# Decoder layer on one core: ScalarE quantises the second group of x and both halves of h for three row tiles, with the order of calls made anew

## The chip, the cores and the metric

The kernel runs on one core of a Trainium2 chip. The metric is the device time of one execution in microseconds; the time before is a median of 151.63 us over 3 runs (151.56 to 151.91). The profile is of one execution of its own.

## The reference

One decoder layer with the norms behind the residual sums, for x of 8 x 56 rows of 256 in float32:

```python
x = _layernorm(x + attn(x, Wqkv, Wproj))                   # causal, 16 heads of 16
x = _layernorm(x + xattn(x, ctx_2048, itok, W_kvc, ...))   # 16 heads, keys at qs - 8 .. qs of 1500
x = _layernorm(x + ffn(x, w1, g1, w2, g2, w3, g3))

def _act_quant(x):
    scale = 127.0 / jnp.clip(jnp.max(jnp.abs(x), axis=-1, keepdims=True), 0.0001, None)
    return jnp.clip(jnp.round(x * scale), -128, 127) / scale
def _linear_bit(x, w, g):                                  # ternary weights
    return jnp.einsum('bsd,od->bso', _act_quant(_rmsnorm(x, g)), _ternary_quant(w))
h = jax.nn.silu(_linear_bit(x, w1, g1)) * _linear_bit(x, w2, g2)     # 1024 wide
ffn = _linear_bit(h, w3, g3)
```

What matters here is that the input of the feed-forward part is quantised twice, once with the gains g1 and once with g2 (the two "groups" of x), and that h, 1024 wide, is quantised before the last product. All token ids are below 128, so the cross attention looks only at a window of 128 keys.

## The kernel before

All five engines have a queue of their own, written out by hand as a list of calls, and the queues meet only in semaphores. An engine takes its calls strictly in the order of its list. The order of each list is therefore what sets when things happen; the change rewrites the lists.

The 448 rows are four row tiles of 112 (two batch entries each), index t = 0 to 3. There are three parts.

- Self attention, eight half tiles: on TensorE `scores`, `prob_turn` (transposes), `values`, `attn_turn` and `project`; on VectorE `soft`, `turned_prob`, `normalise`, `attn_turned`, `add1` (residual and statistics) and `norm1`; on ScalarE `exp_s`. Between them lie `unit(0)` to `unit(10)`, which prepare the weights of the cross attention, and `sum_w`, `tanh_w`, `arctanh` on ScalarE and `round_w` on VectorE, which make the ternary weights.
- Cross attention: `latent_turn`, `latent` and 24 `query` calls on TensorE give the queries (`take_turned`, `take_latent` and `take_nope` on ScalarE, `rotate` and `add_rope` on VectorE, a second `add_rope` on GpSimd). Then 16 steps k (batch entry k // 2, half of the heads k % 2): `xscores(k)` on TensorE, `xmaxima(k)` on VectorE, `xexp(k)` on ScalarE (four exponentials with sums), `xrecip(k)` on VectorE, `xnormal(k)` on GpSimd, `xturn(k)` on TensorE, `xturned(k)` on ScalarE, `xvalues(k)` on TensorE, and for each pair `take_context` on ScalarE; the last pair is taken in two halves, `take_context_half(0)` and `(1)`. `context_out(t, 0)` and `(t, 1)` give the output rows of tile t.
- Feed-forward, per tile t, halves k = 2t and 2t + 1 of h: `add2`, `stats2`, `gain_x`, `quant_x`, `worth_x` on VectorE, `root(1, t)` on GpSimd, `turn_x(t)` on TensorE, `take_x(t)` on ScalarE, `up(k)` on TensorE, `gate(k)` on ScalarE (tanh for k < 4, Silu from 4 on, with a table load in `silu_table`), `hidden(k)` on VectorE, `square_h(k)` on ScalarE, `gain_h(k)`, `eps_h(t)` and `root_h(t)` on GpSimd, `largest(k)`, `max_h(t)`, `quant_h(t)`, `worth_h(t)` on VectorE, `scale_h(k)`, `turn_h(k)` on TensorE, `take_h(k)` on ScalarE, `down(t)` on TensorE, `add3`, `stats3`, `norm3` on VectorE. `scale_x2(t)` on ScalarE writes the normalised x that `add3(t)` adds.

The first tiles of the feed-forward part lie between the last steps of the cross attention. `quant_x(t)` computes two factors (L1430) and writes both groups (L1432), both on VectorE. `scale_h(k)` multiplies one half of h by its factor and adds the rounding constant; VectorE does it for the even k (L1490) and ScalarE for the odd ones (L1070). Everything that `turn_h` and `turn_x` transpose waits for these. `hqt`, the transposed h, is one buffer, so `take_h` of a tile waits for `down` of the tile before. Only one PSUM bank serves `turn_x` and the even `turn_h`.

The diff touches `turn_x` and `turn_h` on TensorE, `scale_h` and a new `quant_x` on ScalarE, `quant_x`, `scale_h` and `worth_h` on VectorE, and the order of calls on all four compute engines.

## Time and profile before

| | before |
|---|---|
| median of 3 runs | 151.63 us (151.56 to 151.91) |
| the profiled execution | 151.42 us |
| its span, first to last instruction | 149.5 us |
| mean granted clock of TensorE | 0.948 of full |
| TensorE, VectorE, ScalarE, GpSimd busy | 130.5, 112.4, 102.5, 71.4 us |
| moved by DMA | 12.94 MB |

Times in the rows below are microseconds from the span's start. "Busy" of TensorE is not the same as TensorE at its peak, since matmuls are pipelined and their ends are modelled. Of a group with idle time before it, the profile names the instruction that ended the wait.

### The profile page before, as it was taken

Reading aid. Unit: us, or ns where it says so; the run is one execution under the profiler, and the core shown is the slowest. Engines: PE = TensorE matmul, PEld = TensorE weight load, DVE = VectorE, ACT = ScalarE, POOL = GpSimd, SP = SyncE. Lnnn points to the kernel's source line nnn. Section 1 sums busy time; section 2 is a strip of 40 time slices with the busy share of each in tenths; the row PEclk is TensorE's granted clock in tenths of the full one; section 3 lists DMA queues with packets and bytes.
Section 4 is the critical chain, followed back from the end, with each engine's and each line's share of the span. In section 5 each row is a group of like instructions: output and inputs, shape, how many; then the busy total and the mean of one; then the engine's idle time right before and its main releaser. Section 6 shows DMA issues by size and latency. Waiting matters only on the chain.

```text
span 149.5 us, 2954 instructions
## 1 busy us (share of the span) xinstructions
PE 130.5 (87%) x951; PEld 94.5 (63%) x951; DVE 112.4 (75%) x370; ACT 102.5 (69%) x279; POOL 71.4 (48%) x76
## 2 busy tenths in 40 slices
PE   6999999999999998999978999999999982895520
PEld 2346875865877966787866977785775561564410
DVE  4065767789399966364799889888999999689970
ACT  0334663346643995999999969999888776569400
POOL 8200397013995322525072683478466624594230
PEclk9999999999999999999999999999999999559855
DMA  4999999999300000000000000000000000000013
GB/s 144 341 356 357 241 436 304 274 410 327 98 4 0 2 0 4 0 0 0 0 2 4 0 4 0 0 4 0 0 2 0 4 0 0 2 0 0 2 39 97
DMA packets 5409, 12.94 MB, mean 87 GB/s; under 512 B 1661, under 2 KB 3294, under 8 KB 4750
## 3 DMA queue, kind: packets, MB, share of 16 engines
q1 hardware_dynamic: 5102, 12.19, 24.9%
q10 hardware_dynamic: 288, 0.52, 1.1%
q8 instruction: 9, 0.15, 0.4%
q14 instruction: 10, 0.08, 0.2%
HBM read 12.25 MB, written 0.46 MB: 85 GB/s over the span
## 4 chain that ended last, share of the span: by engine, by line
PE 47%; DVE 26%; ACT 12%; issue 8%; DMA 2%; POOL 1%; SPq 0%; DVEq 0%; ACTq 0%; POOLq 0%
PE banks L319 8%; PE banks L625 6%; PE banks L470 5%; ACT lower L1119 5%; PE banks L460 4%; PE banks L493 4%; DVE big L1390 3%; PE banks L374 3%; PE banks L383 3%; PE banks L346 2%; PE banks L640 2%; DMA lower<-in_wqk 2%; ACT w_t L966 2%; DVE lower L1382 2%; PE banks L431 2%
## 5 line engine op out<-in xcount | busy, mean ns | idle before, releaser
L1119 ACT ACTIVATE lower<-lower,xmin 112x128 f32<-112x128 f32 x64 | 24.7, 390 | 1.9 <-DVE xmin L1560 1.9
L1879 POOL TENSOR_TENSOR lower<-lower,xrec 112x512 f32<-112x512 f32 x16 | 17.3, 1082 | 17.7 <-DVE xrec L1568 17.6
L933 ACT ACTIVATE lower<-banks 128x448 f32<-128x448 f32 (+3 forms) x38 | 18.3, 485 | 10.3 <-PE banks L374 3.9
L1560 DVE CUSTOM_DVE_ANT_0 lower<-banks,xmask 112x128 f32<-112x128 f32 x64 | 14.7, 285 | 5.4 <-PE banks L625 5.2
L1826 POOL TENSOR_TENSOR rstd<-veps,mhalf 112x1 f32<-112x1 f32 (+1 forms) x12 | 9.0, 750 | 18.5 <-DVE veps L1308 15.6
L625 PE MATMUL banks<-ka,big 128*112 128x128 f32 x128 | 17.1, 276 | 0.9 <-DVE big L1390 0.9
L625 PEld LDWEIGHTS banks<-ka,big 128*112 128x112 f32 x128 | 15.3, 177 | 2.5 <-issue 2.3
L319 PE MATMUL banks<-cst,lower 112*128 112x112 f32 (+1 forms) x104 | 15.2, 270 | 1.3 <-POOL lower L1879 0.9
L1842 POOL TENSOR_TENSOR big<-lower 64x448 f32<-64x448 f32 x8 | 10.8, 1347 | 10.8 <-DVE lower L1382 10.7
L470 PE MATMUL banks<-wvo,lower 128*112 128x256 f32 x64 | 15.1, 381 | 0.1
L319 PEld LDWEIGHTS banks<-cst,lower 112*128 112x128 f32 (+1 forms) x104 | 11.4, 140 | 5.8 <-issue 4.7
L1851 POOL TENSOR_TENSOR stage<-stage,g_b 112x512 f32<-112x512 f32 x8 | 11.0, 1378 | 7.5 <-DVE stage L1462 7.5
L1382 DVE TENSOR_TENSOR lower<-banks,cst 128x448 f32<-128x448 f32 x16 | 9.7, 620 | 4.1 <-PE banks L460 4.0
L470 PEld LDWEIGHTS banks<-wvo,lower 128*112 128x112 f32 x64 | 11.0, 177 | 2.4 <-issue 0.4
L1119 ACT ACTIVATION_READ_ACCUMULATOR lower<-lower,xmin 112x1 f32 x64 | 12.2, 190 | 0.0
L933 ACT ACTIVATE big<-banks 64x448 f32<-64x448 f32 x16 | 8.6, 536 | 4.3 <-PE banks L460 4.1
L319 PE MATMUL banks<-ident,stage 112*128 112x112 f16 x48 | 5.1, 243 | 6.9 <-DVE stage L1432 3.6
L493 PE MATMUL banks<-lower,stage 128*112 128x512 bf16 x32 | 10.0, 447 | 0.0
L319 PEld LDWEIGHTS banks<-ident,stage 112*128 112x128 f16 x48 | 3.5, 114 | 10.1 <-issue 7.0
L640 PE MATMUL banks<-lower,vx 128*64 128x224 f32 x64 | 9.5, 375 | 0.0
L1036 ACT ACTIVATE stage<-banks 128x448 bf16<-128x448 int16 x12 | 6.3, 540 | 3.4 <-PE banks L319 2.8
L1027 ACT ACTIVATE lower<-lower 128x448 f32<-128x448 f32 x8 | 4.5, 573 | 5.4 <-PE banks L319 3.5
(149 smaller groups left out, 302.6 us busy)
## 6 DMA issues: line engine op xcount, KB each, us to landing
stage<-in_w_o SPq DMA_DIRECT2D x1, 2048.0 KB, 14.6
stage<-in_w SPq DMA_DIRECT2D x2, 1024.0 KB, 18.5
stage<-in_w_ukuv SPq DMA_DIRECT2D x2, 512.0 KB, 7.7
kv_t<-in_kv_win SPq DMA_DIRECT2D x1, 1024.0 KB, 8.3
kv_n<-in_w SPq DMA_DIRECT2D x1, 1024.0 KB, 23.2
stage<-in_w_uq SPq DMA_DIRECT2D x1, 768.0 KB, 6.3
lower<-in_x_t ACTq DMA_DIRECT2D x2, 256.0 KB, 3.6
lower<-in_wqk SPq DMA_DIRECT2D x2, 256.0 KB, 4.1
```

The costliest lines, as they stand in the source:

```text
L319: return nc.tensor.transpose(dst, src, eye)
L470: last = mm(bank[7][0:R, 0:E], ctxt[:, p, t * R:(t + 1) * R], wvo[:, p, :], start=(p == 0), stop=(p == XP - 1))
L493: last = mm(bank[up_banks(k)[g]][0:R, :], xqt[:, t % 2, g, c, :], wt[g][:, c, hf * 512:(hf + 1) * 512], start=(c == 0), stop=(c == EC - 1))
L625: last = mm(o[0:R, i * WIN:(i + 1) * WIN], qf[:, b // BH, 4 * hf + i, b % BH, :, :].rearrange("p q s -> p (q s)"), ka[:, b, :], start=True ...
L640: last = mm(bank[2][a * XC:(a + 1) * XC, hf * 4 * S:(hf + 1) * 4 * S], vx[:, b, :], xpt[:, k % 2, :, a * S:(a + 1) * S], start=True, stop= ...
L933: return nc.scalar.activation(dst, src, ACT.Copy, scale=scale)
L1119: last = nc.scalar.activation(xprob[:, k % 4, i, :], xprob[:, k % 4, i, :], ACT.Exp, bias=xmin[:, k % 4, i:i + 1], scale=-1.0, accum_out=x ...
L1382: nc.vector.tensor_tensor(rot[:, n % 2, kind - 1, :, :, :], o, (qcos, qsin)[kind - 1], ALU.mult).then_inc(s_qi, 1)
L1560: last = nc.vector.tensor_tensor_reduce(xprob[:, k % 4, i, :], bank[4 + k % 2][0:R, i * WIN:(i + 1) * WIN], xmask[:, k // 2, :], 1.0, -2.0 ...
L1842: g.tensor_tensor(qf[XC:P, n // 4, 2 * (n % 4):2 * (n % 4) + 2, :, 1, :], r[:, 0, :, :, :], r[:, 1, :, :, :], ALU.add).then_inc(s_qf, 1)
L1851: g.tensor_tensor(hg[:, t % 2, k % 2, 0:512], hraw[:, t % 2, cols], g3b[:, cols], ALU.mult).then_inc(s_hg, 1)
L1879: g.tensor_tensor(xprob[:, k % 4, :, :], xprob[:, k % 4, :, :], xrec[:, k % 3, :].unsqueeze(2).broadcast_to([R, 4, WIN]), ALU.mult).then_i ...
```

## The change

ScalarE gets a `quant_x(t)` that quantises the second group of x for tiles 0, 1 and 2; VectorE keeps the two factors and the first group (and both groups of tile 3). `scale_h` on ScalarE takes either half; it is called for both halves of tiles 0 to 2, while for tile 3 VectorE keeps the even one. The counters `s_xq` and `s_hq` become one semaphore for each tile and group, `s_fx` tells ScalarE that the factors are there, and `worth_h` waits for `s_rr3`. And the calls of the four compute engines are put into a new order; no call of the taken path is added to or dropped from the lists apart from those above, and the DMA queue is unchanged.

```diff
-                    pe.wait_ge(s_xq, 2 * t + g + 1)
+                    pe.wait_ge(s_xq[t][g], 1)
...
-                pe.wait_ge(s_hq[hf], t + 1)
+                pe.wait_ge(s_hq[t][hf], 1)
...
+            def quant_x(t):                                     # ScalarE
+                act.wait_ge(s_fx, t + 1)
+                nc.scalar.activation(xg[:, t % 2, 1, :], xg[:, t % 2, 1, :], ACT.Copy, bias=QMAGIC, scale=fs[:, t, 9:10]).then_inc(s_xq[t][1], 1)
...
             def scale_h(k):                                     # ScalarE
-                t = k // 2
+                t, hf = k // 2, k % 2
...
-                nc.scalar.activation(hg[:, t % 2, 1, 0:512], hg[:, t % 2, 1, 0:512], ACT.Copy, bias=QMAGIC, scale=fs[:, t, 26:27]).then_inc(s_hq[1], 1)
+                nc.scalar.activation(hg[:, t % 2, hf, 0:512], hg[:, t % 2, hf, 0:512], ACT.Copy, bias=QMAGIC, scale=fs[:, t, 26:27]).then_inc(s_hq[t][hf], 1)
...
-                link(nc.vector.tensor_scalar(f[:, 8:10], f[:, 6:8], QMAX, rstd[:, 1, t, 1:2], ALU.mult, ALU.min))
-                for g in range(2):
-                    nc.vector.tensor_scalar(xg[:, t % 2, g, :], xg[:, t % 2, g, :], f[:, 8 + g:9 + g], QMAGIC, ALU.mult, ALU.add).then_inc(s_xq, 1)
+                nc.vector.tensor_scalar(f[:, 8:10], f[:, 6:8], QMAX, rstd[:, 1, t, 1:2], ALU.mult, ALU.min).then_inc(s_fx, 1)
+                v.wait_ge(s_fx, t + 1)
+                for g in range(1 if t in SCALAR_X else 2):
+                    nc.vector.tensor_scalar(xg[:, t % 2, g, :], xg[:, t % 2, g, :], f[:, 8 + g:9 + g], QMAGIC, ALU.mult, ALU.add).then_inc(s_xq[t][g], 1)
...
             def worth_h(t):
+                v.wait_ge(s_rr3, t + 1)
...
+SCALAR_X = (0, 1, 2)
+SCALAR_H = (0, 1, 2)
```

The new lists, from the feed-forward part's tile 2 on (before and after, one engine a line, waits left out):

```
VectorE before: hidden(2) worth_h(0) scale_h(0) add2(2) xrecip(15) stats2(2) gain_x(2) hidden(3) quant_x(2) worth_x(2) largest(2) max_h(1) largest(3) quant_h(1) worth_h(1) add2(3) stats2(3) gain_x(3) quant_x(3) hidden(4) worth_x(3) hidden(5) scale_h(2) round_w(5) largest(4) ...
VectorE after:  worth_h(0) hidden(2) add2(2) quant_h(0) xrecip(15) stats2(2) gain_x(2) hidden(3) largest(2) quant_x(2) max_h(1) worth_x(2) largest(3) quant_h(1) add2(3) stats2(3) gain_x(3) quant_x(3) round_w(5) hidden(4) worth_x(3) hidden(5) worth_h(1) largest(4) ...
ScalarE before: xexp(15) scale_h(1) xturned(14) take_context(6) gate(3) take_context_half(0) square_h(2) xturned(15) square_h(3) take_context_half(1) take_x(2) tanh_w(5) silu_table gate(4) gate(5) scale_x2(2) scale_h(3) take_x(3) square_h(4) take_h(0) gate(6) ...
ScalarE after:  xexp(15) scale_x2(1) xturned(14) take_context(6) gate(3) take_context_half(0) square_h(2) xturned(15) scale_h(1) square_h(3) take_context_half(1) quant_x(2) tanh_w(5) scale_h(0) scale_h(3) take_x(2) silu_table scale_h(2) gate(4) take_x(3) gate(5) square_h(4) take_h(0) gate(6) ...
TensorE before: xvalues(15) turn_x(2) context_out(3, 1) up(4) up(5) turn_x(3) turn_h(0) up(6) turn_h(1) turn_h(2) up(7) turn_h(3) down(0) turn_h(4) down(1) turn_h(5) down(2) ...
TensorE after:  xvalues(15) context_out(3, 1) turn_x(2) up(4) up(5) turn_x(3) turn_h(0) up(6) turn_h(1) up(7) turn_h(2) turn_h(3) down(0) down(1) turn_h(4) turn_h(5) down(2) ...
```

Earlier in the lists: on TensorE `unit(0)` comes before `scores(1)`, `project(3)` and `query(9)` before `xscores(0)`, `up(2)` after `context_out(2, 0)`. On VectorE `add_rope(2)` and `norm1(3)` come before `xmaxima(0)` and `xrecip(0)` before `add_rope(3)`. On ScalarE `sum_w(5)` comes before `take_turned(1)`, `arctanh` after `xexp(8)` instead of before `xturned(5)`, `tanh_w(3)` after `scale_x2(0)`, which comes after `xturned(6)`. On GpSimd `xnormal(4)` comes before the two `add_rope(4)`, `(5)`, `root(1, 0)` before `xnormal(7)`, and `root_h(2)` after `gain_h(6)`.

## Rows read from the trace of the kernel before

**Rows 1.** The page, busy time of each engine, its share of the span and instructions.
```profile
PE 130.5 (87%) x951; PEld 94.5 (63%) x951; DVE 112.4 (75%) x370; ACT 102.5 (69%) x279; POOL 71.4 (48%) x76
```
**Rows 2.** Windows: busy us of each engine in a stretch, granted clock, DMA.
```profile
60.00:80.00 20.00, 19.07 (x141) 15.32 (x139) 13.39 (x68) 19.85 (x65) 8.67 (x8) 1.00 0.00 0
80.00:100.00 20.00, 19.43 (x132) 15.70 (x131) 17.82 (x83) 18.79 (x66) 11.20 (x10) 1.00 0.01 2
100.00:110.00 10.00, 10.00 (x68) 6.69 (x67) 8.72 (x33) 9.35 (x33) 6.54 (x8) 1.00 0.00 1
110.00:120.00 10.00, 9.31 (x53) 5.64 (x51) 9.40 (x27) 7.86 (x24) 6.64 (x7) 1.00 0.01 2
```
**Rows 3.** The chain that ended last: start, us, engine, tile and line.
```profile
102.66 0.86 PE banks L493 x4
...
107.27 0.55 PE banks L319 x4
...
112.63 0.22 DVE fs L1495
...
126.41 0.36 DVE stage L1432
...
128.57 1.71 PE banks L493 x4
...
133.11 1.39 PE banks L511 x8
...
145.33 0.41 DVE stage L1313
```
**Rows 4.** Groups of VectorE by shape: busy us, mean ns, idle before.
```profile
L1432 DVE TENSOR_SCALAR stage<-stage,fs 112x256 f32<-112x256 f32 x8 | 3.4, 471 | 0.1
...
L1490 DVE TENSOR_SCALAR stage<-stage,fs 112x512 f32<-112x512 f32 x4 | 3.1, 781 | 0.1
```
**Rows 5.** Groups of ScalarE by shape.
```profile
L1070 ACT ACTIVATE stage<-stage,fs 112x512 f32<-112x512 f32 x4 | 2.9, 715 | 1.2 <-DVE fs L1484 1.2
...
L1065 ACT ACTIVATE xn<-res,rstd 112x256 f32<-112x256 f32 x4 | 2.0, 504 | 0.0
```
**Rows 6.** Timeline of VectorE and GpSimd, 112 to 129 us: start, us.
```profile
112.55 1.27 POOL L1851 TENSOR_TENSOR stage<-stage,g_b 112x512 f32<-112x512 f32 x1 [0.63 <-DVE stage L1462]
...
112.88 1.22 DVE L1490 TENSOR_SCALAR stage<-stage,fs 112x512 f32<-112x512 f32 x1
...
114.02 0.41 DVE L1412 TENSOR_TENSOR res<-banks,x 112x256 f32<-112x256 f32 x1
...
118.63 1.28 POOL L1851 TENSOR_TENSOR stage<-stage,g_b 112x512 f32<-112x512 f32 x1 [1.37 <-DVE stage L1462]
118.72 1.59 DVE L1432 TENSOR_SCALAR stage<-stage,fs 112x256 f32<-112x256 f32 x2
...
123.17 0.42 DVE L1412 TENSOR_TENSOR res<-banks,x 112x256 f32<-112x256 f32 x1
...
128.64 0.48 DVE L1490 TENSOR_SCALAR stage<-stage,fs 112x512 f32<-112x512 f32 x1
```
**Rows 7.** Timeline of TensorE and ScalarE, 119 to 127 us.
```profile
119.41 0.36 ACT L933 ACTIVATE lower<-banks 128x224 f32<-128x224 f32 x1
...
120.20 0.45 PE L319 MATMUL banks<-ident,stage 112*128 112x112 f16 x4 [0.84 <-DVE stage L1432]
...
120.48 1.94 PE L470 MATMUL banks<-wvo,lower 128*112 128x256 f32 x8
...
126.90 0.48 PE L319 MATMUL banks<-ident,stage 112*128 112x112 f16 x4 [2.76 <-DVE stage L1432]
```
**Rows 8.** Timeline of ScalarE, 59 to 84 us.
```profile
59.84 0.40 ACT L1119 ACTIVATE lower<-lower,xmin 112x128 f32<-112x128 f32 x1 [1.89 <-DVE xmin L1560]
...
83.92 1.28 ACT L1031 ACT_TABLE_LOAD   x1
```
**Rows 9.** Windows of 1 us around the fall of the granted clock, columns as in rows 2.
```profile
126.00:127.00 1.00, 0.10 (x2) 0.13 (x2) 0.93 (x5) 0.00 (x0) 0.25 (x1) 1.00 0.00 0
...
128.00:129.00 1.00, 0.98 (x6) 0.78 (x7) 1.00 (x4) 0.96 (x3) 0.28 (x1) 0.50 0.03 8
...
134.00:135.00 1.00, 0.49 (x4) 0.24 (x2) 0.83 (x4) 0.54 (x3) 1.00 (x2) 0.99 0.00 0
```

## Prediction before the run

> **What bounds the kernel now.** I read the page first, for the busy time of each engine [rows 1]. TensorE is busy 130.5 of 149.5 us, VectorE 112.4, ScalarE 102.5. That is an average over stages, so the next view is the windows [rows 2]. In them the reader should see a kernel with two halves. From 60 to 120 us ScalarE has almost no idle time (0.15, 1.21, 0.65 and 2.14 us in the four stretches, 4.15 in all), and TensorE has hardly more. VectorE has 6.6 us free in 60 to 80 and 2.2 in 80 to 100, then 1.3 and 0.6. The chain that ended last [rows 3] says the same in order of time: up to 107.8 us it runs on TensorE, then on ScalarE and VectorE; from 111 to 126.8 us it is VectorE almost without a break; from 126.9 to 134.5 it is mostly TensorE, and from there to the end mostly VectorE. So a cut on VectorE is worth little before 107 us and something between 111 and 127.
>
> In the timeline of that stretch [rows 6] add2(2) starts at 114.02 us straight behind scale_h(0), which took 1.22 us, and add2(3) at 123.17, though context_out(3, 1), whose result it adds, ended at 122.42 (120.48 and 1.94) [rows 7]. TensorE waited 0.84 us for the quantised x of tile 2 before it, and 2.76 us for that of tile 3, at 126.90 [rows 7].
>
> **The change, part by part.**
>
> 1. *VectorE sheds work.* Three second-group quantisations at a mean of 0.47 us are 1.4 us; scale_h(0), (2), (4) are 1.22, 0.48 and the third of the four of mean 0.781, together 2.6 us [rows 4, 6]. In sum 4.0 us. The pair of tile 2 took 1.59 us against a mean of 0.94 for two, and scale_h(0) took 1.22 against 0.48 for scale_h(2); the long ones lay beside a GpSimd multiply (112.55 to 113.82 and 118.63 to 119.91) [rows 6]. The Trainium skill, "SBUF — State Buffer", section "Who interferes with whom", states that a VectorE tensor_scalar in its two-port mode and a GpSimd instruction exclude each other for a whole instruction. The trace agrees (1.22 beside one, 0.48 without); by the rule the relief is 4.0 us, as the rows sum it; by the undisturbed prices it would be 3 × 0.3 and 3 × 0.48, 2.3 us.
>
> 2. *ScalarE takes it on.* A quantisation of 112x256 isn't in the trace on ScalarE. The nearest row, a 112x256 copy with a scale from a tile, has a mean of 0.504 us; scale_h on ScalarE has 0.715 [rows 5]. I take 0.50 (bounds 0.40 and 0.70). So ScalarE gains 3 × 0.50 + 3 × 0.715, 3.6 us. Two of the quantisations, 1.0 us, fall into the stretch with 4.15 us of idle; the other 2.6 us fall behind 119.8 us. The Trainium skill, "ScalarE: Activation LUTs", section "Rules for kernel authors", sends multiplies and adds to VectorE, not ScalarE; the rows agree for one instruction alone (0.48 against 0.715), and that side of it is the slower rival below.
>
> 3. *New semaphores.* s_fx takes the place of the in-engine wait on the two factors; the others only split counters. VectorE waited for that result before as well. Nothing: the wait was there, bounds 0 and 0.1 us for each tile. worth_h gets a wait on a GpSimd root that has passed: nothing.
>
> 4. *The order up to 60 us.* PE's projection of tile 3, query(9), add_rope(2) and norm1(3) now all come before xmaxima(0), and add_rope(3) stands behind xrecip(0), which waits for xexp(0), which waits for take_turned(1). By following the queues with the row durations I get xexp(1), the start of the full ScalarE stretch, about 1.0 us later than 59.84 [rows 8]; bounds 0 (it had waited 1.89 us there, so it was not ScalarE's own work that set it) and 1.7. sum_w(5) is pulled to before that stretch, which costs nothing, since ScalarE has 1.89 us free there.
>
> 5. *The order from 60 to 119.8 us.* Same work on TensorE. ScalarE: start 1.0 later, 1.0 us more work, so 2.0 of 4.15 us of idle are used up, and 2.15 are left for waits. scale_h(1) stays inside the stretch, arctanh with its two table loads of 1.28 us [rows 8] moves from before xturned(5) to behind xexp(8), tanh_w(3) moves two exponentials back. In my walk ScalarE has no idle from xexp(1) to xturned(6) and little after, and TensorE waits about 1 us for xturn(7), behind GpSimd's root(1, 0), but gains as much because xturn(4) no longer waits for it. What is queued behind a late xturned is the next xvalues, then take_context and context_out. Drift of the last half context copy, 119.41 before [rows 7]: 0.3 us later, bounds 0 and 1.5.
>
> 6. *context_out(3, 1) ahead of turn_x(2).* It had to wait behind turn_x(2) until 120.48, while its last input was copied at 119.77 (119.41 and 0.36) [rows 7]. It can now start at 119.8: gain 0.7 us. Bounds 0 (the copy comes late, part 5) and 0.7. The cover for the removed scale_h(0): hidden(2), add2(2) and hidden(3) move up by 0.5 to 0.8 us on VectorE, but the copy can't move up, since TensorE's own queue ends xvalues(15) at 119.3. So most of the 1.22 us is not cashed.
>
> 7. *add2(3) follows at once.* worth_h(1), two small steps, is moved behind hidden(5), and one quantisation is off VectorE, so add2(3) isn't at 123.17 but as context_out(3, 1) ends: gain 0.7 us, bounds 0.3 and 0.75 (122.42 against 123.17). With part 6 turn_x(3) goes from 126.90 to 125.5.
>
> 8. *From turn_x(3) to the end.* scale_h(2) and (4) leave VectorE, round_w(5) comes ahead of hidden(4), and ScalarE does quant_x(2), tanh_w(5), scale_h(0), scale_h(3), take_x(2), the Silu table load and scale_h(2) in one row before gate(4): 0.5 + 1.1 + 0.7 + 0.7 + 0.5 + 1.5 + 0.7, 5.7 us from 119.8, so gate(4) starts at 125.5 and doesn't end before 126.2. hidden(4) is then ready only some 0.6 us earlier than before (126.94), but up(6) waits on take_x(3) too and goes from 128.57 [rows 3] to about 127.1. After that each tile's scale_h on ScalarE costs 0.7 where VectorE needed 0.5 to 0.9, and add3(0), quant_h(3) and scale_h(6) come 1.5 to 2 us earlier. Net 0.2 us more gain, bounds -0.8 and +0.6.
>
> **The sum.** +0.3 (part 5), -0.7 (6), -0.7 (7), -0.2 (8) = -1.3 us. Against the profiled execution's 151.42 us (1.9 outside its span of 149.5) that is 150.1; the median of the runs shown is 151.63, 0.2 above, so I say 150.3.
>
> **Rivals.**
>
> *The clock doesn't fall (gain 2.5 to 3).* After the 2.76 us without a matmul the granted clock went from 1.00 to 0.50, from 2.4 to 1.2 GHz, and came back at 134 us; in between up(6) took 1.71 us, down(0) 1.39 [rows 3, 9]. An up stage at the full clock took 0.86 us [rows 3], so the two cost 0.85 us each more, down(0) an estimated 0.35 and the turns between them 0.4: 2.5 us, of which half reaches the end, since the GpSimd multiplies of h lie beside them. In the new order that gap is cut into three of about 1.3, 1.1 and 0.5 us, so it can stay at full: -1.3 - 1.2 = -2.5, 149.1 us. Against it: the total idle time before up(6) is hardly less. The Trainium skill, "TensorE: Matmul & The Clock Gate", section "Part 1: The HAM clock gate", states that the clock halves after idling and returns after sustained work; the trace agrees (0.50 behind the gap), and by that rule a stretch whose work is not broken off stays at 2.4 GHz, which would make it 149.1 us.
>
> *ScalarE becomes the bound (slower).* Place: the stretch from xexp(1) to the last half context copy. If the 4.15 us of idle before are real waits that stay, the 1.0 us later start and the 1.0 us of added work come on top: the copy ends at 121.8 instead of 119.77. context_out(3, 1) then starts 1.3 us later than before, add2(3) 0.6 later, and the 5.7 us row in front of gate(4) makes that about 0.9: 152.5 us. It decides once the copy ends later than about 121.2 us. For it speaks that ScalarE's share in 60 to 100 us is 97% [rows 2]; against it that its waits there end on TensorE and VectorE, and these are relieved.
>
> *The gains and losses cancel (no change).* Part 5 at 1.3 to 1.6 us: 151.5 us. A shift of the whole order that is caught again by the full TensorE queue gives the same.
>
> **How the numbers follow.** My forecast, faster with the clock fallen as before: 0.45, its own range 149.6 to 151.2. Clock stays up: 0.21. ScalarE bound: 0.26. Cancel: 0.08. 0.2% (0.3 us) is about what a measurement of this kernel can tell from no change. So faster 0.66, same 0.08, slower 0.26. The range must reach into both rivals: below to 148.6 (the clock's case with its upper bound of part 8), above to 152.4 (the slower case less a little); each leaves out about 1 in 10.
>
> **What would show it.** Right: xexp(1) at 60.3 to 61.5 us; ScalarE idle in 60 to 120 us under 3 us; context_out(3, 1) before turn_x(2) and starting within 0.3 us of the end of the half context copy, at 119.8 to 120.5; add2(3) within 0.1 us of its end, at 121.6 to 122.3; TensorE's wait before turn_x(3) under 1.5 us instead of 2.76; VectorE busy 108 to 109 us, ScalarE 106; the new ScalarE quantisation at 0.50. Wrong: a half context copy later than 121.2 us, an xexp(1) more than 1.7 us late, or a new wait of VectorE on ScalarE's gate(4) or (5) longer than 0.5 us. The walk of parts 4 and 5 is the weakest step: it chains some two hundred calls with undisturbed durations, and an order that waits at one more place than I saw loses the whole gain.

## The result and the profile after

The changed kernel takes 147.59 us (median of 6 runs, 146.36 to 150.46) against 151.88 us for the kernel before on the same chip (6 runs, 151.56 to 153.23): a ratio of 0.971 with a 95% interval of 0.968 to 0.975. Two later comparisons on other chips gave 0.975 [0.971, 0.978] and 0.976 [0.970, 0.982]. So the change is worth 3.6 to 4.4 us by the ratios, where I had forecast 1.3 and a range down to 148.6 us. Ratios leave disturbed executions out (those over 1.5% above the fastest of the same kernel), so that a ratio and the quotient of two medians can differ, most in e4, where 3 of 12 executions are left, and in e6, where 3 of 6 are. The profiled execution of the changed kernel, 150.46 us, is a long one because its first scores start 2.8 us late.

That last point needs care before any time of the two traces is set beside the other. These rows are from the kernel before and stand nowhere above: the first projection, the first matmul of scores(0), one of TensorE's waits in the middle, and GpSimd's gain_h(4) and (5) in the tail.

```profile
4.73 6.28 PE L374 MATMUL banks<-lower 128*128 128x448 f32 x16 [0.37 <-DMA lower<-in_wqk]
11.48 0.29 PE L398 MATMUL banks<-causal,big 64*64 64x224 bf16 x4 [0.47 <-DVE big L1328]
78.15 0.57 PE L319 MATMUL banks<-cst,lower 112*128 112x112 f32 x4 [0.91 <-POOL lower L1879]
128.72 3.35 POOL L1851 TENSOR_TENSOR stage<-stage,g_b 112x512 f32<-112x512 f32 x2 [2.47 <-DVE stage L1462]
```

And these from the timeline of the changed kernel, of TensorE, ScalarE, VectorE and GpSimd in order of time, answering to [rows 6 to 8]:

```profile
4.95 8.88 PE L375 MATMUL banks<-lower 128*128 128x448 f32 x16 [0.59 <-DMA lower<-in_wqk]
14.30 0.29 PE L399 MATMUL banks<-causal,big 64*64 64x224 bf16 x4 [0.47 <-DVE big L1341]
...
62.73 0.40 ACT L1124 ACTIVATE lower<-lower,xmin 112x128 f32<-112x128 f32 x1 [1.76 <-DVE xmin L1577]
...
120.44 0.60 PE L643 MATMUL banks<-lower,vx 128*64 128x224 f32 x4
...
121.08 0.36 ACT L932 ACTIVATE lower<-banks 128x224 f32<-128x224 f32 x1
121.49 1.98 PE L471 MATMUL banks<-wvo,lower 128*112 128x256 f32 x8 [0.46 <-ACT lower L932]
...
123.79 0.42 DVE L1425 TENSOR_TENSOR res<-banks,x 112x256 f32<-112x256 f32 x1
...
125.21 1.91 PE L494 MATMUL banks<-lower,stage 128*112 128x512 bf16 x8 [1.53 <-ACT stage L1035]
...
127.52 0.45 PE L320 MATMUL banks<-ident,stage 112*128 112x112 f16 x4 [0.41 <-DVE stage L1446]
...
128.89 1.07 PE L494 MATMUL banks<-lower,stage 128*112 128x512 bf16 x4
...
131.44 1.04 PE L512 MATMUL banks<-w_t,stage 128*112 128x256 bf16 x8
...
135.74 0.36 PE L320 MATMUL banks<-ident,stage 112*128 112x112 f16 x4 [1.14 <-ACT stage L1074]
...
139.96 1.93 PE L512 MATMUL banks<-w_t,stage 128*112 128x256 bf16 x8 [0.41 <-ACT stage L1035]
...
143.20 1.26 DVE L1326 TENSOR_SCALAR stage<-stage,mv,rstd 112x256 f32<-112x256 f32 x3
```

The first column is the time from the span's start, which holds the first projection: its weights land at nearly the same time (the first matmul on them starts at 4.73 before and 4.95 here), but its 16 matmuls take 6.28 us before and 8.88 here. The profile has the granted clock at 1.00 in both, so the cause stays open. scores(0) stands at 11.48 before and at 14.30 here, and anywhere from 11.41 to 13.68 in the experiments. So I subtract it everywhere. Below, "at 113.2" means 113.2 us behind the first scores of the same execution. Read in that way the first exponentials of xexp(1) are at 48.43 (before 48.36), xvalues(15) at 106.14 (107.28), context_out(3, 1) at 107.19 (109.00), turn_x(3) at 113.22 (115.42), down(0) at 117.14 (121.42), down(3) at 125.66 (129.77), and the last norms at 128.90 (133.00). The 4.1 us are made in two places: 1.1 up to xvalues(15), and 3.1 between there and down(0). Behind down(0) 0.2 are lost again, with down(2) and down(3) at half the clock, where before it was down(3) alone.

The busy times of the changed kernel's page, as [rows 1]:

```profile
PE 132.1 (89%) x951; PEld 94.7 (64%) x951; DVE 108.0 (73%) x364; ACT 105.0 (71%) x285; POOL 69.6 (47%) x76
```

Its windows, with the columns of [rows 2]: the first two moved by 2.8 us to cover the same work as there, the others in the tail:

```profile
62.80:82.80 20.00, 20.00 (x148) 16.14 (x148) 11.68 (x70) 19.89 (x69) 7.77 (x7) 1.00 0.00 1
82.80:102.80 20.00, 19.41 (x127) 15.46 (x127) 17.32 (x76) 18.86 (x60) 9.45 (x8) 1.00 0.01 2
...
130.00:132.00 2.00, 2.00 (x22) 1.50 (x19) 1.74 (x5) 2.00 (x6) 1.64 (x3) 1.00 0.00 0
...
136.00:138.00 2.00, 1.63 (x12) 1.38 (x11) 1.86 (x7) 1.88 (x5) 0.72 (x2) 0.63 0.00 0
```

Its groups by shape, answering to [rows 4, 5]:

```profile
L1074 ACT ACTIVATE stage<-stage,fs 112x512 f32<-112x512 f32 x7 | 4.9, 713 | 0.4 <-DVE fs L1498 0.4
...
L1446 DVE TENSOR_SCALAR stage<-stage,fs 112x256 f32<-112x256 f32 x5 | 1.7, 352 | 0.1
L1046 ACT ACTIVATE stage<-stage,fs 112x256 f32<-112x256 f32 x3 | 1.5, 505 | 0.4 <-DVE fs L1443 0.4
L1504 DVE TENSOR_SCALAR stage<-stage,fs 112x512 f32<-112x512 f32 x1 | 0.5, 487 | 0.0
```

TensorE is now busy without a break in the first window (19.07 before), the clock is still at 1.00 (2.4 GHz) where it had been 0.50 (1.2 GHz), and it falls later, in the last two down stages. VectorE's quantisation has a mean of 0.352 us, not 0.471, though the instruction is the same.

### The profile page after: what moved, and what is told of

Its sections match the earlier page's. It is cut to its first block, busy times and chain, and to the rows that moved or that the text cites. A ratio compares the mean times of both kernels' runs of the same rounds, so it can differ in the third digit from the quotient of the medians.

```text
span 148.6 us, 2958 instructions
## 1 busy us (share of the span) xinstructions
PE 132.1 (89%) x951; PEld 94.7 (64%) x951; DVE 108.0 (73%) x364; ACT 105.0 (71%) x285; POOL 69.6 (47%) x76
## 4 chain that ended last, share of the span: by engine, by line
PE 57%; DVE 27%; issue 6%; POOL 3%; DMA 3%; ACT 0%; SPq 0%; DVEq 0%; POOLq 0%
PE banks L461 9%; PE banks L320 9%; PE banks L628 8%; PE banks L375 4%; PE banks L471 4%; PE banks L643 3%; PE banks L417 3%; PE banks L384 3%; PE banks L359 3%; DMA lower<-in_wqk 3%; PE banks L347 2%; DVE big L1403 2%; PE banks L403 2%; PE banks L432 2%; DVE lower L1395 2%
## 5 line engine op out<-in xcount | busy, mean ns | idle before, releaser
L320 PE MATMUL banks<-cst,lower 112*128 112x112 f32 (+1 forms) x104 | 15.8, 272 | 0.6 <-POOL lower L1890 0.6
L1862 POOL TENSOR_TENSOR stage<-stage,g_b 112x512 f32<-112x512 f32 x8 | 10.1, 1270 | 4.0 <-PE banks L320 2.8
L494 PE MATMUL banks<-lower,stage 128*112 128x512 bf16 x32 | 8.2, 385 | 1.5 <-ACT stage L1035 1.5
L375 PE MATMUL banks<-lower 128*128 128x448 f32 x16 | 8.9, 725 | 0.6 <-DMA lower<-in_wqk 0.6
L1341 DVE TENSOR_SCALAR big<-banks,cst 128x448 f32<-128x448 f32 x4 | 2.5, 678 | 7.8 <-PE banks L375 7.8
L461 PE MATMUL banks<-lower,wqr 96*128 96x224 f32 x32 | 7.7, 363 | 0.1
```

The lines of the kernel that those rows point to most:

```text
L320: return nc.tensor.transpose(dst, src, eye)
L375: last = mm(bank[QK_BANK[m]][:, 0:N], wqk_t[:, c, m * P:(m + 1) * P], xt[:, c, :, 0:S], start=(c == 0), stop=(c == EC - 1))
L461: last = mm(o[:, j * HN:(j + 1) * HN], w, qct[:, f * HN:(f + 1) * HN], start=True, stop=True)
```

## The experiments

Each line below is one profiled execution; the columns are the starts behind the first scores, and the time and ratio are those of the timed runs. The last column is the start of the last norms. turn_h(4) stands ahead of down(1) in the old list and behind it in the new one.

| kernel | median, ratio to before [95%] | xvalues(15) | turn_x(3) | down(0) | turn_h(4) | last norms |
|---|---|---|---|---|---|---|
| before | 151.45 to 151.94 on five chips | 107.28 | 115.42 | 121.42 | 124.53 | 133.00 |
| changed | 147.59, 0.971 [0.968, 0.975] | 106.14 | 113.22 | 117.14 | 121.44 | 128.90 |
| e1 before, clock held to down(0) | 151.70, 1.000 [0.996, 1.004] | 107.30 | 115.42 | 119.98 | 124.21 | 132.82 |
| e2 new front | 151.50, 1.001 [0.997, 1.005] | 107.30 | 115.42 | 120.80 | 124.50 | 132.32 |
| e3 order alone | 149.88, 0.988 [0.984, 0.992] | 106.41 | 114.80 | 118.73 | 123.21 | 131.02 |
| e4 moved work alone | 151.84, 0.990 [0.984, 0.996] | 107.99 | 115.32 | 121.38 | 125.59 | 133.18 |
| e5 swap undone | 147.97, 0.974 [0.969, 0.978] | 106.15 | 113.91 | 119.31 | 122.93 | 129.18 |
| e6 before, xnormal(4) early | 151.99, 0.990 [0.984, 0.995] | 106.51 | 114.64 | 120.71 | 123.82 | 131.65 |
| e7 before, two swaps | 151.76, 0.996 [0.992, 1.000] | 107.31 | 114.95 | 120.60 | 124.27 | 132.11 |
| e8 changed, clock held | 146.47, 0.967 [0.964, 0.969] | 106.15 | 113.23 | 117.16 | 121.46 | 127.71 |
| e9 moved work, new tail | 148.82, 0.981 [0.976, 0.986] | 107.95 | 114.76 | 118.68 | 122.97 | 130.43 |
| e10 only scale_h moved | 148.06, 0.977 [0.974, 0.980] | 106.40 | 113.74 | 117.67 | 121.96 | 128.71 |
| e11 only quant_x moved | 150.31, 0.993 [0.990, 0.996] | 106.15 | 114.28 | 118.20 | 122.69 | 130.51 |
| e12 xnormal(4) late again | 147.60, 0.969 [0.964, 0.973] | 106.26 | 113.34 | 117.26 | 121.56 | 128.62 |
| e13 scale_h(0) back | 147.77, 0.979 [0.974, 0.984] | 106.15 | 113.76 | 117.68 | 121.97 | 129.43 |
| e14 scale_h(2), (4) back | 149.18, 0.985 [0.981, 0.989] | 106.15 | 113.76 | 117.69 | 122.17 | 129.99 |
| e15 changed again | 147.52, 0.975 [0.971, 0.978] | 106.24 | 113.32 | 117.25 | 121.55 | 129.01 |
| e16 moved work, clock held to down(0) | 151.56, 0.998 [0.995, 1.001] | 107.98 | 115.31 | 119.66 | 124.34 | 133.62 |
| e17 as e8, beside e18 | 147.24, 0.966 [0.960, 0.971] | 106.15 | 113.29 | 117.21 | 121.51 | 127.76 |
| e18 changed, third time | 148.23, 0.976 [0.970, 0.982] | 106.15 | 113.22 | 117.15 | 121.44 | 128.29 |

The columns up to turn_h(4) repeat within 0.12 us where the list is the same. The last one does not: the clock falls at another moment in other executions, and three of the changed kernel gave 128.90, 129.01 and 128.29. It moves in the old list too. In e2, whose tail is that of the kernel before, turn_h(4) is level with before (124.50 and 124.53), but down(3) ran at the full clock, and the last norms start 0.7 us earlier:

```profile
141.57 1.05 PE L511 MATMUL banks<-w_t,stage 128*112 128x256 bf16 x8 [0.55 <-DVE stage L1497]
```

So a difference of under 0.7 us in that column says little, unless the same down stages ran at half the clock, as in e13 and e15.

**The clock alone.** After the result my first theory was the clock rival, so the first run put it to the test.

```diff
 up(5, 3)
+for _ in range(12): mm(bank[2][:, :], wt[0][:, 0, 0:P], wt[0][:, 0, 0:512], start=True, stop=True)   # result unused
...
 turn_x(3)
+for _ in range(2): mm(bank[2][:, :], wt[0][:, 0, 0:P], wt[0][:, 0, 0:512], start=True, stop=True)
```

> The kernel before with nothing changed but filler products on TensorE (128x512, bfloat16) in the gap of 2.8 us between up(5) and turn_x(3), 12 of them, and 2 behind turn_x(3). They write a bank that is free there. Theory (the clock): 1.5 to 2 us of the gain come from the granted clock staying at 1.00 where it fell to 0.50 for 6.6 us; then this kernel is 1.2 to 2.4 us faster than before (ratio 0.984 to 0.992), and up(6), up(7) and down(0) take 0.9, 0.9 and 1.05 us. Rival (order only): the stretch is bound by ScalarE, VectorE and GpSimd calls and the clock doesn't matter; then within 0.3 us of before, though the clock stays up.

Measured: 151.70 us, no difference. TensorE kept its clock up to down(0), which came at 119.98 instead of 121.42, but turn_h(4) only 0.3 us earlier. I had expected 1.2 to 2.4 us; the rival without a gain held. Rows of TensorE, GpSimd and VectorE:

```profile
129.37 3.28 POOL L1853 TENSOR_TENSOR stage<-stage,g_b 112x512 f32<-112x512 f32 x2 [2.25 <-PE banks L319]
129.51 1.42 DVE L1492 TENSOR_SCALAR stage<-stage,fs 112x512 f32<-112x512 f32 x1
...
134.98 1.43 DVE L1492 TENSOR_SCALAR stage<-stage,fs 112x512 f32<-112x512 f32 x1
...
136.56 0.53 PE L319 MATMUL banks<-ident,stage 112*128 112x112 f16 x4 [3.19 <-DVE stage L1492]
136.88 1.92 PE L511 MATMUL banks<-w_t,stage 128*112 128x256 bf16 x8
```

The reader is to see the wait: 3.19 us for scale_h(4) on VectorE (L1492). The 1.4 us that TensorE won went into that wait, during which its clock fell after all (0.55 of full from 136 to 138 us), so that down(1) took 1.92. So e1 prices the clock up to down(0) only: no run held it to the end in the old order, and e2 shows that down(3) at the full clock is worth 0.7 us at the last norms there too. And both scale_h took 1.42 us beside GpSimd's gain_h, where [rows 6] have 0.48 for one that started ahead of gain_h (128.64 and 128.72).

**The parts of the lists.** Front, order and moved work each by themselves. e2 takes the changed lists only up to xscores(0); e3 is the changed kernel with both owner lists emptied:

```diff
-SCALAR_X = (0, 1, 2)
-SCALAR_H = (0, 1, 2)
+SCALAR_X = ()
+SCALAR_H = ()
...
             quant_h(t)                # VectorE, tiles 0 to 2
+            scale_h(2 * t)
```

> The kernel before with the new order of calls only up to the branch (about 50 us), so that project(3), query(9), add_rope(2), norm1(3) and sum_w(5) are moved ahead; behind it the old order, and no work moved between engines. My prediction held that this part loses about 1 us at xexp(1). Theory now (front neutral): the first xscores and xexp(1) stand at the same distance from the first scores as before, and the time is within 0.5 us of before. Rival (front gains): 1 us or more faster. Rival (front loses, the prediction's part 4): 0.5 to 1 us slower.

> The changed kernel with the work given back to VectorE: it quantises both groups of x of all tiles and the even half of h, scale_h(2t) directly behind quant_h(t); the new order of calls is kept. Theory (order carries it): the order is worth at least two thirds, so 2.5 to 4 us faster than before. Rival (the moved work carries it, as parts 1 and 7 of the prediction lean on): at most 1.5 us faster, since VectorE has its 4 us of work back between 92 and 140 us.

e4 is the opposite, the lists of before with the calls moved (tile 2 shown; quant_x(0) and (1) stand behind xturned(7) and (11), and scale_h(0), (2) ahead of scale_h(1), (3)):

```diff
 take_context_half(1)      # ScalarE
+quant_x(2)
...
+scale_h(4)
 scale_h(5)
...
-scale_h(4)                # VectorE
```

> The kernel before with only the work moved: ScalarE quantises the second group of x for tiles 0 to 2 and scales both halves of h for tiles 0 to 2, in the old order of calls, each new call just ahead of the call that needs it. Theory (order carries it): 0 to 1 us faster, perhaps slower, since the old order fills ScalarE. Rival (moved work carries it): 2 us or more faster. Both together should come near 4.3 us only if the two parts add up.

The front is neutral. The order alone is worth 1.8 us by its ratio; I had expected 2.5 or more, and the rival 1.5 or less, so neither held. The moved work alone has a median equal to that of before and its last norms 0.2 us later, but a ratio of 0.990, 1.5 us, from the three executions that the ratio keeps: what it is worth lies between nothing and 1.5 us. Together they give 3.6 to 4.4. At the last norms of the profiles the order alone is 2.0 us earlier, the moved work alone 0.2 later, and both together 4.1 earlier: 2.3 us exist only in both. By the ratios, with the few executions behind that of e4, it is only 0.3 to 1.1 us. The rows of e4 show where the moved work is lost in the old order:

```profile
106.34 0.27 PE L320 MATMUL banks<-ident,stage 112*128 112x112 f16 x2 [0.77 <-ACT stage L1048]
...
134.20 0.21 DVE L1501 TENSOR_SCALAR fs<-fs 112x1 f32<-112x1 f32 x1
...
136.30 1.33 ACT L1076 ACTIVATE stage<-stage,fs 112x512 f32<-112x512 f32 x2
...
137.16 0.53 PE L320 MATMUL banks<-ident,stage 112*128 112x112 f16 x4 [2.77 <-ACT stage L1076]
```

TensorE waits 0.77 us for quant_x(1) on a ScalarE that is full there, and xvalues(15) is 0.7 later than before. In the tail the factor of tile 2 is ready at 134.2 + 0.2, but scale_h(4) stands behind two copies, a square and scale_x2(3) in ScalarE's old list and starts 1.9 us later; TensorE waits 2.77 us for it. That place was my choice in e4; no run moved scale_h(4) alone further ahead in the old list. In the changed kernel ScalarE stands ready and waits 0.4 us for that factor (L1498 in the group of L1074 above).

**The swaps.** e5 takes the first of these back in the changed kernel; e7 makes both in the kernel before.

```diff
+context_out(3, 1)         # TensorE
 turn_x(2)
-context_out(3, 1)
...
-worth_h(1)                # VectorE
 add2(3)
...
 hidden(5)
+worth_h(1)
```

> The changed kernel with one pair of TensorE calls put back: turn_x(2) ahead of context_out(3, 1). Against the changed kernel. Theory (in the new order TensorE's small gaps before turn_x(3) are what keep its clock at full, and the swap is part of that): context_out(3, 1) starts 0.7 us later, add2(3) and turn_x(3) move back by 0.4 to 0.7, and TensorE's wait before turn_x(3) grows from 0.41 us to 1 or more. If the granted clock still stays at 1.00 up to up(7), the kernel is 3.6 us faster than before, at about 148.1; if the clock falls with it, 2 us faster, at about 149.7. Rival (VectorE's own queue sets turn_x(3), the swap is covered): no loss, 147.5 us, and turn_x(3) as early behind the first scores as in the changed kernel (113.2 us).

> The kernel before with parts 6 and 7 of the prediction alone: context_out(3, 1) ahead of turn_x(2), and worth_h(1) behind hidden(5). The prediction's own sum for these is 1.4 us, so 150.4. Theory after the first runs: context_out(3, 1) starts 0.65 us earlier, turn_x(3) 0.7 to 1.0 us earlier, but the clock still falls and scale_h(4) on VectorE still sets turn_h(4), so 0.5 to 1.0 us faster, about 151. Rival (with the gap before turn_x(3) shortened the clock stays up, but scale_h(4) is still the wait): the granted clock is 1.00 to 134 us and the time is still only 1 us shorter. Rival (nothing, the gain lies in the moved work): 151.8.

Undoing the swap moves context_out(3, 1) from 107.19 to 108.20 and turn_x(3) by 0.7 us, and up(6) and up(7) fall to half the clock again (1.54 and 1.91 us). With the clock fallen I had expected 149.7 us, and it is 147.97. The end moves by only 0.3, since the clock is then up in the down stages; against e8, where it is up in them too, the last norms are 1.5 us later. In e7 context_out(3, 1) is 0.63 us earlier but turn_x(3) only 0.47, where I had 1.4 for the two parts, and the time is 0.996 of before, 0.6 us, which its interval hardly tells from none.

**The middle.**

```diff
                 xnormal(3)
-                g.wait_ge(s_xnorm, 4)
+                xnormal(4)
+                g.wait_ge(s_xnorm, 5)
                 add_rope(4)
                 add_rope(5)
                 g.wait_ge(s_qf, 6)
-                xnormal(4)
```

> The kernel before with one GpSimd call moved: xnormal(4) directly behind xnormal(3), ahead of add_rope(4) and add_rope(5). Theory (the 1.15 us that the changed kernel has won by the last half context copy come from the waits of TensorE for xnormal(4), 0.91 us at 78.15, and add_rope, 0.42 us at 81.49): the wait for xnormal(4) goes, xvalues(15) starts 0.5 to 0.9 us earlier behind the first scores than in the kernel before (107.3 us), and the kernel is 0.3 to 0.9 us faster, 151.0 to 151.5. Rival (these waits are only handed on, to add_rope(5) or to xturn(6)): xvalues(15) within 0.2 us of before and no difference in time.

> The changed kernel with GpSimd's xnormal(4) back behind add_rope(4) and add_rope(5). Theory (0.8 of the 1.15 us that the changed kernel has won by the last context copy is this one call, as the kernel before with it alone had xvalues(15) 0.77 us earlier behind the first scores): TensorE waits for xnormal(4) again by 0.5 to 0.9 us, xvalues(15) starts at 106.7 to 107.0 us behind the first scores instead of 106.14, and the time is 0.5 to 0.9 us longer than that of the changed kernel, 148.1 to 148.5. Rival (the new order of the other calls takes care of it, or the loss is caught in a wait behind): xvalues(15) within 0.2 us of 106.14 and 147.6.

In the kernel before, this one move brings xvalues(15) forward by 0.77 us, the wait of 0.91 at 78.15 is gone, and the marks up to turn_h(4) follow by 0.7 to 0.8. The ratio, 0.990, says 1.5 us, from three executions; in the profile the last norms are 1.35 us earlier, with the clock up in the last down stage (1.05 against 1.93). The medians of all its runs differ by 0.05 us only, so the marks up to turn_h(4) are the firmer evidence, and what the call is worth in time stays open. Taken back in the changed kernel it costs nothing. Its rows say why:

```profile
77.29 2.30 POOL L1890 TENSOR_TENSOR lower<-lower,xrec 112x512 f32<-112x512 f32 x2
...
79.32 0.60 PE L320 MATMUL banks<-cst,lower 112*128 112x112 f32 x4
```

TensorE's new list has a piece of query and xvalues(3) ahead of xturn(4), so it asks for xnormal(4) at 79.32, when the first of these two multiplies is long done. The order closes the same wait in two ways, and one suffices.

**Tail and middle apart.** e9 is e4 with the changed lists from here on:

```diff
 xvalues(15) / hidden(3) / square_h(3) / gain_h(3)     # TensorE / VectorE / ScalarE / GpSimd
-(the list of before)
+(the changed list)
```

> The kernel before with the work moved to ScalarE, and the new order only from xvalues(15), hidden(3), square_h(3) and gain_h(3) on; the order up to there is the old one. Against before. Theory (tail and work together carry the part that neither has alone, the middle carries the 1.15 us up to xvalues(15)): xvalues(15) starts as late as before, 107.3 us behind the first scores, and the kernel is 2.5 to 3.2 us faster, 148.7 to 149.4. Rival (the early end of the middle is needed for the tail to work, so that the clock falls again): 1 us faster or less, 150.9, with a granted clock of 0.50 before down(0). Rival (the middle is hidden anyway and the tail is all): 4.2 us faster, 147.6.

It starts the tail 0.67 us later than before and ends 2.57 earlier: from xvalues(15) to the last norms it takes 22.5 us, against 25.7 before, 24.6 with the order alone and 25.2 with the moved work alone. The new tail needs no early middle.

**Which of the moved calls.** All from the changed kernel; the calls go back to their places behind quant_h on VectorE.

```diff
 SCALAR_X, SCALAR_H = (0, 1, 2), (0, 1, 2)      # the changed kernel, and e15
+SCALAR_X, SCALAR_H = (), (0, 1, 2)             # e10
+SCALAR_X, SCALAR_H = (0, 1, 2), ()             # e11
+SCALAR_X, SCALAR_H = (0, 1, 2), (1, 2)         # e13
+SCALAR_X, SCALAR_H = (0, 1, 2), (0,)           # e14
```

> The changed kernel with quant_x of tiles 0 to 2 given back to VectorE; ScalarE keeps scale_h(0), (2), (4). Theory (what the moved work is worth in the new order, 2.4 us between 149.9 and 147.5, comes from scale_h(2) and (4), which stood on VectorE ahead of turn_h(4) and turn_h(6), 1.32 and 1.07 us of TensorE's waits there): nearly all of it stays, 147.6 to 148.2. Rival (it is quant_x(2), which frees VectorE ahead of turn_x(3)): half or more is lost, 148.8 to 149.8, and turn_x(3) stands 0.8 us or more later behind the first scores than in the changed kernel (113.2 us).

> The changed kernel with scale_h of tiles 0 to 2 given back to VectorE, directly behind quant_h; ScalarE keeps the quantisations. The other half of the pair. By the theory that scale_h carries it: 149.2 to 149.9, with waits of over 1 us before turn_h(4) and turn_h(6) on VectorE. By the rival that quant_x does: 147.8 to 148.5. If each alone keeps some and the two sums don't add up to 2.4 us, the work is on one queue and only its sum counts.

> The changed kernel with scale_h(0) alone given back to VectorE, directly behind quant_h(0); scale_h(2) and (4) and the quantisations stay on ScalarE. With all three given back turn_x(3) came 1.06 us later behind the first scores and the end 1.6 us later. Theory (scale_h(0) stands in VectorE's row in front of turn_x(3), and everything behind turn_x(3) follows it): turn_x(3) at 114.2 instead of 113.2 behind the first scores, and the end 1.0 us later. Rival (scale_h(0) is covered by the wait for context_out(3, 1), and the loss is made by the other two): turn_x(3) within 0.2 us of 113.2 and no difference to the changed kernel.

> The other half: scale_h(2) and (4) given back to VectorE, directly behind quant_h(1) and (2); scale_h(0) stays on ScalarE. Theory (they cost only what VectorE is late with turn_h(4) and turn_h(6)): turn_x(3) at 113.2 to 113.7 behind the first scores, the end 0.6 us later than in the changed kernel. Rival (these two carry most of the 1.6 us): the end 1.2 us or more later, with waits of over 1 us before turn_h(4) and turn_h(6) on VectorE.

> The changed kernel itself once more, on the chip of these runs: the time against which the other three are read. By the first result 0.971 of before; the turns and stages of the tail lie as in the first profile (turn_x(3) 113.2, down(0) 117.1, down(3) 125.7 behind the first scores), with up(6) and up(7) at the full clock.

Giving back the quantisations (e10) costs 0.5 us at turn_x(3); its ratio of 0.977 can't be told from the 0.971, 0.975 and 0.976 of the changed kernel. Giving back all three scale_h (e11) costs 0.96 at turn_x(3) and 1.50 at the end, read against e15, and its ratio is 0.993. Against e15 on the same chip scale_h(0) alone costs 0.44 at turn_x(3) and 0.42 at the end, and scale_h(2) and (4) 0.44 and 0.98; the two sums, 0.88 and 1.40, come near e11's. The rows of e14 show the price of scale_h(2) and of scale_h(4), in a queue with no slack:

```profile
126.11 0.45 PE L320 MATMUL banks<-ident,stage 112*128 112x112 f16 x4 [0.93 <-DVE stage L1444]
...
127.71 2.51 POOL L1862 TENSOR_TENSOR stage<-stage,g_b 112x512 f32<-112x512 f32 x2 [2.76 <-PE banks L320]
...
133.48 0.90 DVE L1502 TENSOR_SCALAR stage<-stage,fs 112x512 f32<-112x512 f32 x1
...
134.52 0.55 PE L320 MATMUL banks<-ident,stage 112*128 112x112 f16 x8 [1.32 <-DVE stage L1502]
```

scale_h(2) stands in front of add2(3) and costs what it takes alone, 0.4 to 0.5 us, and TensorE's wait before turn_x(3) is 0.93 where the changed kernel has 0.41. My rival of e13 and e14, that one of them carries it all, fell; so did my 1.0 us for scale_h(0), which takes 0.49 in e13 and not 1.22.

**The clock with the moved work, and in the changed kernel.** e16 is e4 with 9 and 2 extra matmuls at the places of e1. e8 is the changed kernel with 14 in the waits of the tail, and e17 and e18 are e8 and the changed kernel side by side.

```diff
 up(5, 3)          +2    turn_x(3)      +2
 down(0, 5, 6)     +3    down(1, 7, 8)  +4     # behind a wait for hidden(6), since they write its bank
 turn_h(4)         +1    turn_h(7)      +1    down(2, 9, 10)  +1
```

> The kernel before with the work moved to ScalarE in the old order, and 9 extra matmuls (bf16, 128x512) behind up(5) and 2 behind turn_x(3), which hold TensorE's clock. Theory (the clock pays only where nothing else is waited for; in the old order the wait for scale_h of tile 2 stands behind down(0), on ScalarE now, 2.77 us): down(0) starts 1 us or more earlier, turn_h(4) moves by less than 0.4, no difference to the old order with the work moved (151.8). Rival (with scale_h off VectorE the clock's gain passes on, and it is what the two halves of the change have only together): turn_h(4) and the end 1 us or more earlier, 150.5 or less.

> The changed kernel with 14 extra matmuls (bf16, 128x512) on TensorE whose results nobody reads, in the waits of the tail: 2 behind up(5), 2 behind turn_x(3), 3 behind down(0), 4 behind down(1), 1 behind turn_h(4), 1 behind turn_h(7), 1 behind down(2). Theory (the clock has a price only where no other engine is waited for, and in the changed kernel's tail down(2), 1.92 us, and down(3), 1.93 us, ran at half of it): the granted clock is 1.00 to the end, down(2) and down(3) take 1.05, and since their results are waited for directly by the last adds and norms, the time is 0.8 to 1.3 us shorter than that of the changed kernel, about 146.6 against a before of 151.9. Rival (the gain is given back in a wait for scale_h or the Silu gate, as in the first run with fillers; or the fillers delay the turns): the clock stays up and the time is that of the changed kernel, 147.5 to 147.9.

> The changed kernel with the 14 extra matmuls in the tail once more, now on the same chip as the changed kernel itself. If the clock's price in the last two down stages is real, it is 0.8 to 1.2 us faster than the changed kernel beside it; if the first result was the chip's, within 0.3 us of it.

> The changed kernel itself, as the other side of the comparison with the filler kernel: 0.971 to 0.975 of before, 147.5 us.

In e16 down(0) is 1.7 us earlier and turn_h(4) 1.25, more than I expected, but TensorE then stands for 3.64 us, all three down stages behind it run at half the clock, and the end is no earlier. The clock up to down(0) is not the link between order and moved work. In the changed kernel holding the clock does pay: the first columns are level, the last down stages take 1.17 and 1.05 us instead of 1.92 and 1.93 (1.63 and 1.62 in e18), and on the same chip the filler kernel takes 147.24 us against 148.23; the intervals of the two ratios overlap by 0.0003, so this gain is likely, not certain. Its ratio to before was 0.967 and 0.966 in two comparisons; it is the fastest of all. The rows of e17, TensorE and the window:

```profile
135.21 1.17 PE L512 MATMUL banks<-w_t,stage 128*112 128x256 bf16 x8 [0.17 <-ACT stage L1043]
...
137.72 1.05 PE L512 MATMUL banks<-w_t,stage 128*112 128x256 bf16 x8 [0.37 <-ACT stage L1043]
```
```profile
136.00:138.00 2.00, 1.63 (x17) 0.99 (x16) 1.86 (x8) 1.66 (x5) 0.55 (x1) 1.00 0.04 8
```

## Where the prediction was right and wrong

*Parts 1 and 2, the moved work.* ScalarE's side was right: the new quantisation takes 0.505 us (0.50), scale_h 0.713 (0.715), and its two groups grew by 3.5 us (3.6), though its busy time rose by only 2.5. On VectorE's side the total came near by luck: it is busy 108.0 us, 4.4 less (forecast 4.0), but with the order alone and no work moved it is already busy 2.3 us less, 110.1, and the moved work takes 2.1 more, near the 2.3 that I had given for the undisturbed prices. I had also read the 0.48 of scale_h(2) as one without a GpSimd multiply beside it. It had one: it started at 128.64, gain_h(4) at 128.72.

*Part 3, the semaphores.* No wait of its own was seen; ScalarE stands 0.4 us in all for the factors of its three quantisations.

*Part 4, the front.* Wrong: xexp(1) 0.07 us later, not 1.0, and the front alone is neutral (e2). I had followed the queues with row durations from call to call and had put down each shift as a delay of what came last. Part 5 started from this 1.0 us.

*Part 5, the middle.* Wrong in sign, the first term of the sum that failed: xvalues(15) and the last half context copy are 1.15 us earlier, not 0.3 later. I looked for what the added ScalarE work would delay, and saw the new position of xturn(4) only as a wait handed on; the wait of 0.91 us for xnormal(4) was in the trace, and taking it away alone gives 0.77 (e6). ScalarE's idle time came out as I said, 2.8 us in the four stretches (under 3), but it was TensorE whose waits counted: it was busy 20.00 of 20 us in the first of them, 19.07 before. The slower rival had its mechanism right for the old order, where the moved work does delay xvalues(15), by 0.7 (e4).

*Part 6.* Right: context_out(3, 1) starts 0.41 us behind the start of the copy and gains 0.66 on it (0.7).

*Part 7.* Over-sized: 0.4, not 0.7. add2(3) did not start as context_out(3, 1) ended but 0.3 us later (121.49 and 1.98 against 123.79), behind VectorE's own queue. VectorE was still the bound.

*Part 8, the tail.* The step that failed most. From turn_x(3) to the last norms I gave 0.2 us; it is 1.9. The 0.2 put at nothing both the clock and what VectorE's calls do to GpSimd's. Of the 6.00 us from turn_x(3) to down(0) 3.92 are left. The clock has 1.44 of that (e1: 4.56), the rest is up(7) that no longer stands behind scale_h(2) on VectorE; in e1 that wait was 0.79. But in e1 the 1.44 did not reach the end, so VectorE and GpSimd must be earlier too. I had priced scale_h and the quantisations by their own durations and left out what they do to GpSimd. In the kernel before gain_h(4) and (5) took 3.35 us beside VectorE's scale_h(2) and round_w(5); in the changed list neither stands beside them, and the pair takes 2.50, and 2.51 in e14, where scale_h(2) is on VectorE again. It also takes 2.50 in e3, so this relief comes from the order. From turn_x(3) to the last norms it is 17.58 us before, 16.22 with the order alone, 15.68 in the changed kernel and 17.86 with the moved work alone. The Trainium skill, "SBUF — State Buffer", section "Who interferes with whom", says of VectorE in its two-port mode and GpSimd that whichever issues first has the shared ports for the whole instruction, while the other is blocked. The traces agree and show both cases: in e1 gain_h(4) started 0.14 us ahead of scale_h(2), which took 1.42 us, and in the kernel before scale_h(2) started 0.08 us ahead of gain_h(4) and took 0.48, while the pair of gain_h was stretched by 0.8. In part 1 I had applied that rule to VectorE's side alone.

*The rivals.* The clock stayed up in the stretch that the first one named, but its reasoning was wrong: held up to down(0), the clock alone is worth nothing in the old order (e1, e16), and 1 us of it is still to be had (e8). Its forecast of 149.1 us was the nearest, by luck. The sum, by parts: middle 1.15, context_out 0.66, add2(3) 0.4, and 1.9 behind turn_x(3), 4.1 us, where I had -0.3, 0.7, 0.7 and 0.2. What stays open is how the 1.9 splits between clock and ports, since the last norms of the same kernel differ by 0.7 us between executions. No run kept scale_h(2) and round_w(5) clear of gain_h in the old order with the same calls; e4 took scale_h(2) away, and there gain_h(4) still took 1.66 us beside round_w(5).

## What to carry to other kernels

Each wait that a trace shows on the engine that sets the end is a candidate gain of a new order, and it is to be read off before one asks what the added work will delay. An instruction moved off VectorE pays only if the receiving engine's list lets it run when its input is ready: the same work moved in the old list gave nothing at the last norms, in the new one 2.1 us. And what a fallen clock costs is set by the wait behind it: the 1.4 us won in e1 went into a wait for VectorE, while in the changed kernel's last down stages holding it (e8, e17) gave about 1 us. So it is worth trying last, when the waits behind it are gone.

## What the runs showed of the hardware

The start of the first scores differed by 2.9 us between executions (11.41 to 14.30 us), though the weights of the first projection had landed within 0.3 us of one another (its first matmul started at 4.64 to 4.95): in the longest of them the first matmuls on these weights took up to 1.11 us each in place of 0.54. All marks behind it in the same list agree within 0.12 us up to the tail. In the changed kernel the granted clock stood at 1.00 through TensorE's waits of 1.53, 1.07 and 1.14 us and fell to 0.50 only behind the last, between 136 and 137 us; which down stage ran at half the clock differed between executions of one kernel. VectorE's 112x512 multiply (scale_h) took 0.48 or 0.49 us alone, and the same in the three traces where it started 0.05 to 0.15 us ahead of a GpSimd multiply; it took 0.90 to 1.52 wherever one had started before it (15 times in these traces). The same work on ScalarE had a mean of 0.709 to 0.723 us in every trace.
